# Group norm and linear attention: two row groups on each DMA queue, every output taken out by VectorE, statistics in chunks of 10 and 6

## The diff under test

SyncE now stores and loads row groups 0 and 1 of each part, ScalarE row groups 2 and 3, and a load waits only for the store of its own row group. ScalarE's load of the last part stands after its `vk_copies`; its other loads stand in its program one part behind its stores. Chunks 8, 10 and 12 are taken out by VectorE like the others. The batches of the statistics hold chunks 0 to 9 and 10 to 15. VectorE makes its two copies of `VK` ahead of the statistics of chunks 14 and 15, and TensorE projects two chunks before each of the two averages of the second batch. The load of `bv` is issued earlier, and VectorE waits for it only before its first `VK`.

```diff
-    BATCH = 8
-    BATCHES = G // BATCH
+    BOUNDS = (0, 10, G)
+    BATCHES = len(BOUNDS) - 1
-    BY_ACT = (8, 10, 12)
@@ the two queues
+        def load_part(eng, p, c, r):
+            at_least(eng, s_y[c][r], (p - 1) * 16)
+            eng.dma_start(part(p, c, r), rows(x_v, p, c, r)).then_inc(s_x[p % 2][c], 16)
+        def store_part(eng, p, c, r):
+            eng.dma_start(rows(out_v, p, c, r), part(p, c, r)).then_inc(s_y[c][r], 16)
@@ sync
-            for p in range(1, IMAGES - 1):
+            for p in range(IMAGES):
                 for c in range(PARTS):
-                    sp.wait_ge(s_y[c], p * R * 16)
-                    load(p + 1, c, (0, 2, 1, 3))
+                    results_done(sp, p, c)
+                    for r in (0, 1):
+                        store_part(sp, p, c, r)
+                    if p + 2 < IMAGES:
+                        for r in (0, 1):
+                            load_part(sp, p + 2, c, r)
@@ scalar, per image
                 if not first:
                     vk_copies(p - 1)
+                    load(p, PARTS - 1)
                 if not tail:
                     mean_taken(p, 1)
+                if stores:
+                    store(p - 1, 0)
+                if not tail:
                     variance_taken(p, 1)
-                if stores:
-                    store(p - 1, 0, (2, 0, 3, 1))
-                if not tail:
                     shifts_taken(p)
                 if stores:
-                    store(p - 1, 1, (2, 0, 3, 1))
+                    load(p + 1, 0)
+                    store(p - 1, 1)
                 if not tail:
                     bias_taken(p)
-                    ksum_taken(p)
                     k_out(p, 0, 0)
                     k_out(p, 0, 1)
+                    ksum_taken(p)
                     kT_taken(p, 0, 0)
...
                 if not tail:
                     kT_taken(p, 1, 1)
                     q_out(p)
                 if stores:
-                    store(p - 1, PARTS - 1, (2, 0, 3, 1))
+                    load(p + 1, PARTS - 2)
+                    store(p - 1, PARTS - 1)
@@ tensor, per image
                     if not tail:
-                        if u == 0:
-                            mean_product(p, 1)
-                        if u == 1:
-                            variance_product(p, 1)
...
                         for g in range(EARLY + 2 * u, EARLY + 2 * u + 2):
                             project(p, 0, g)
+                        if u == 0:
+                            mean_product(p, 1)
+                        if u == 1:
+                            variance_product(p, 1)
...
-                    if not first:
+                    if not first and v < FOURS - 1:
                         output(p - 1, SLOTS0 + 2 + 2 * v)
                 if not tail:
                     transpose_k(p, 1, 0)
+                if not first:
+                    output(p - 1, G - 2)
@@ vector
             def result(p, g):
-                if by_act(p, g):
-                    return
...
-            dve.wait_ge(s_small, 4 * 16)
...
-                    for g in range(LEFT + 1, G - 1):
+                    for g in range(LEFT + 1, G - 2):
                         statistics(p, g)
                 if not first:
                     vk_copies(p - 1)
                 if not tail:
-                    statistics(p, G - 1)
+                    for g in range(G - 2, G):
+                        statistics(p, g)
```

More of the change, by code:

```diff
@@ L88, in bass_groupnorm_linear_attention @@
         kmean = sb("kmean", [P, 1])
-        minus_half = sb("minus_half", [P, BATCH])
+        minus_half = sb("minus_half", [P, G])
         bn = sb("bn", [P, G, HALVES, 6])
@@ L124, in bass_groupnorm_linear_attention @@
         s_x = [[sem(f"s_x{i}_{g}") for g in range(PARTS)] for i in range(2)]
-        s_y = [sem(f"s_y{g}") for g in range(PARTS)]
+        s_y = [[sem(f"s_y{g}_{r}") for r in range(R)] for g in range(PARTS)]
         s_memset = sem("s_memset")
@@ L160, in bass_groupnorm_linear_attention @@
         s_done = sem("s_done")
-        s_tmp = sem("s_tmp")
-        s_sum = sem("s_sum")
         block = ctx.enter_context(nc.Block())
@@ L196, in batch, with width @@
         def batch(b):
-            return slice(b * BATCH, (b + 1) * BATCH)
+            return slice(BOUNDS[b], BOUNDS[b + 1])
+        def width(b):
+            return BOUNDS[b + 1] - BOUNDS[b]
         def out_banks(p, g):
@@ L203, in out_banks @@
             return ps_ring[:, :, :]
[L205 to L212, removed]
-            if by_act(p, g):
-                eng.wait_ge(s_tmp, acts_before(p, g + 1))
-            else:
-                eng.wait_ge(s_done, p * G + g + 1 - acts_before(p, g + 1))
         def results_done(eng, p, c):
-            eng.wait_ge(s_done, p * G + (c + 1) * PART - acts_before(p, (c + 1) * PART))
-            at_least(eng, s_sum, acts_before(p, (c + 1) * PART))
+            eng.wait_ge(s_done, p * G + (c + 1) * PART)
         def out_depth(p):
@@ L237, in _ @@
             sp.dma_start(W_nat[D:P, :], Wk).then_inc(s_weights, 16)
-            def load(p, c, groups):
-                for r in groups:
-                    sp.dma_start(part(p, c, r), rows(x_v, p, c, r)).then_inc(s_x[p % 2][c], 16)
             for c in range(PARTS):
-                load(0, c, (0, 1))
+                for r in (0, 1):
+                    load_part(sp, 0, c, r)
                 if c == 1:
@@ L250, in _ @@
                             .then_inc(s_small, 16)
+                    sp.dma_start(bv_all[:, :], bv.rearrange("(a n) -> a n", a=1).to_broadcast([P, C]))\
+                        .then_inc(s_small, 16)
             sp.wait_ge(s_x[0][PARTS - 3], R * 16)
             sp.dma_start(Wv_nat, Wv.rearrange("(o p) c -> p o c", p=P)).then_inc(s_wv, 16)
-            sp.dma_start(bv_all[:, :], bv.rearrange("(a n) -> a n", a=1).to_broadcast([P, C])).then_inc(s_small, 16)
             for c in range(PARTS):
@@ L257, in _ @@
                     sp.wait_ge(s_wc, 2 + CC)
-                load(1, c, (0, 2, 1, 3))
-            for p in range(1, IMAGES - 1):
+                for r in (0, 2, 1, 3):
+                    load_part(sp, 1, c, r)
+            for p in range(IMAGES):
                 for c in range(PARTS):
-                    sp.wait_ge(s_y[c], p * R * 16)
-                    load(p + 1, c, (0, 2, 1, 3))
-            for c in range(PARTS):
[L267 to L271, removed]
+                    results_done(sp, p, c)
+                    for r in (0, 1):
+                        store_part(sp, p, c, r)
+                    if p + 2 < IMAGES:
+                        for r in (0, 1):
+                            load_part(sp, p + 2, c, r)
+            for c in range(PARTS):
+                for r in range(R):
+                    sp.wait_ge(s_y[c][r], IMAGES * 16)
         @block.gpsimd
@@ L299, in deviations @@
                 spreads = bn[:, batch(b), :, 2::3]
-                neg = neg_mean[p % 2][:, batch(b)].unsqueeze(2).broadcast_to([P, BATCH, PIECES])
+                neg = neg_mean[p % 2][:, batch(b)].unsqueeze(2).broadcast_to([P, width(b), PIECES])
                 d, d2, e = dev[:, batch(b), :], dev2[:, batch(b), :], e2[:, batch(b), :]
@@ L325, in fold @@
                 pool.wait_ge(s_taken, MISC["var", p, b] + 1)
-                nc.gpsimd.tensor_tensor(a, gvar[:, batch(b)], minus_half[:, :], ALU.pow).then_inc(s_pow, 1)
+                nc.gpsimd.tensor_tensor(a, gvar[:, batch(b)], minus_half[:, batch(b)], ALU.pow).then_inc(s_pow, 1)
                 pool.wait_ge(s_pow, p * BATCHES + b + 1)
@@ L330, in fold @@
                     at_least(pool, s_proj, R * half_no(p, 0))
-                for g in range(b * BATCH, (b + 1) * BATCH):
+                for g in range(BOUNDS[b], BOUNDS[b + 1]):
                     nc.gpsimd.tensor_scalar(W_fold[:, g, :], W_four[:, g, :], scale_a[p % 2][:, g:g + 1], 1.0,
@@ L354, in residual @@
                                         ALU.mult, ALU.add).then_inc(s_res, 1)
[L356 to L361, removed]
             def ksum_times_beta(p):
@@ L394, in _ @@
                         residual(p - 1, g)
-                    for g in range(G):
-                        if by_act(p - 1, g):
-                            add_taken(p - 1, g)
                 if p + 1 < IMAGES:
@@ L406, in mean_taken @@
                 act.wait_ge(s_misc, MISC["mean", p, b] + 1)
-                nc.scalar.activation(neg_mean[p % 2][:, batch(b)], ps_misc[:, 0:BATCH], ACT.Copy, scale=-1.0)\
+                nc.scalar.activation(neg_mean[p % 2][:, batch(b)], ps_misc[:, 0:width(b)], ACT.Copy, scale=-1.0)\
                     .then_inc(s_taken, 1)
@@ L411, in variance_taken @@
                 act.wait_ge(s_misc, MISC["var", p, b] + 1)
-                nc.scalar.activation(gvar[:, batch(b)], ps_misc[:, 0:BATCH], ACT.Copy, bias=EPS).then_inc(s_taken, 1)
+                nc.scalar.activation(gvar[:, batch(b)], ps_misc[:, 0:width(b)], ACT.Copy, bias=EPS).then_inc(s_taken, 1)
```

(69 more changed lines are left out.)

## The computation

```python
xn  = group_norm(x, groups=32, eps=1e-5)           # without weights
q   = einsum('bcn,dc->bdn', xn, Wq) + bq
k   = einsum('bcn,dc->bdn', xn, Wk) + bk
v   = einsum('bcn,oc->bon', xn, Wv) + bv
vk  = einsum('bcn,bdn->bcd', v, k)
out = x + gamma * einsum('bcd,bdn->bcn', vk, q) + xn
```

## The kernel as it stood

| what | value |
| --- | --- |
| median of three runs (lowest to highest) | 1382.13 us (1372.98 to 1386.03) |
| the profiled execution: its time, its span | 1380.4 us, 1378.7 us |
| PE busy | 1185.3 us (86%) |
| DVE busy | 930.3 us (67%) |
| POOL busy | 646.7 us (47%) |
| ACT busy | 291.4 us (21%) |
| DMA moved | 271.69 MB, mean 197 GB/s |
| mean granted TensorE clock | 0.961 |
| DVE busy in 640-650, 650-660, 660-670, 670-680 us | 7.32, 8.30, 7.83, 9.97 us |
| PE busy in the same four stretches | 10.00, 10.00, 8.95, 7.92 us |
| PE waited for `VK` from DVE before the first output of an image | 51.6 us in 15 waits, longest 5.4 us |
| granted clock in 680-690 and in 690-700 us | 1.00, 0.66 |

### Profiler output for the unedited kernel

One profiled execution on the slowest core, in us unless ns is written; L12 is line 12 of the kernel. 1 busy time (PEld: TensorE's weight loads), 2 busy tenths in 40 slices (PEclk: granted clock), 3 DMA queues, 4 the chain that ended last, 5 costly groups with the idle time before them and its releaser, 6 DMA issues.

```text
span 1378.7 us, 25377 instructions
## 1 busy us (share of the span) xinstructions
PE 1185.3 (86%) x10260; PEld 418.6 (30%) x10260; DVE 930.3 (67%) x1139; ACT 291.4 (21%) x579; POOL 646.7 (47%) x1002
## 2 busy tenths in 40 slices
PE   0798989899997988979889897988979889898995
PEld 0333323232332323223232332323323232332321
DVE  4377675858767585776858768585675857758555
ACT  3122112222121222112212122221212221122220
POOL 1308264452734536255462744526345362644524
PEclk9899999999999999989999999999999999999998
DMA  9923857758575784847858576684757858577356
GB/s 244 229 62 111 245 163 225 235 154 250 167 233 176 214 254 132 248 142 218 260 151 247 147 236 199 185 267 129 244 154 214 252 137 256 150 238 221 93 153 244
DMA packets 83172, 271.69 MB, mean 197 GB/s; under 512 B 16752, under 2 KB 16752, under 8 KB 83056
## 3 DMA queue, kind: packets, MB, share of 16 engines
q1 hardware_dynamic: 42096, 135.82, 35.1%
q10 hardware_dynamic: 40960, 134.25, 31.3%
HBM read 135.79 MB, written 134.22 MB: 196 GB/s over the span
## 4 chain that ended last, share of the span: by engine, by line
PE 64%; DMA 14%; DVE 8%; issue 5%; ACT 4%; SPq 2%; POOL 1%; ACTq 1%; DVEq 0%; POOLq 0%
PE ps_p L638 32%; PE ps_ring L706 16%; PE ps_S L664 10%; DMA X<-in_x_dram 7%; DMA out_dram<-X 7%; DVE bn L814 3%; DVE xT L827 3%; ACT k_rows L463 3%; PE ps_misc L649 2%; SPq L241 2%; ACTq L502 1%; PE ps_misc L618 1%; ACT q_rows L468 1%; PE ps_misc L600 1%; DVE VK L844 1%
## 5 line engine op out<-in xcount | busy, mean ns | idle before, releaser
L638 PE MATMUL ps_p<-X,W_fold 32*128 32x512 f32 x4096 | 523.6, 636 | 12.1 <-POOL W_fold L332 12.1
L861 DVE TENSOR_TENSOR X<-ps_ring,X 128x1024 f32<-128x1024 f32 x201 | 245.2, 1220 | 310.0 <-PE ps_ring L706 309.8
L814 DVE BATCH_NORM_STATS2 bn<-X 128x6 f32<-128x512 f32 x512 | 319.5, 675 | 68.6 <-DMA X<-in_x_dram 60.8
L706 PE MATMUL ps_ring<-q_rows,VK 64*32 64x512 f32 x3936 | 279.0, 624 | 51.8 <-DVE VK L844 51.6
L827 DVE STREAM_TRANSPOSE xT<-X 128x1024 f32<-128x1024 f32 x256 | 303.0, 1218 | 11.7 <-PE ps_S L664 11.7
L353 POOL TENSOR_SCALAR X<-X,scale_a,beta 128x1024 f32<-128x1024 f32 x256 | 302.9, 1207 | 14.8 <-issue 14.8
L664 PE MATMUL ps_S<-xT,kT 128*64 128x512 f32 x1024 | 258.4, 610 | 38.6 <-DVE xT L827 27.5
L638 PEld LDWEIGHTS ps_p<-X,W_fold 32*128 32x128 f32 x4096 | 198.8, 193 | 250.7 <-issue 229.7
L360 POOL TENSOR_TENSOR X<-k_rows,X 128x1024 f32<-128x1024 f32 x45 | 105.9, 2353 | 252.4 <-ACT k_rows L492 252.4
L706 PEld LDWEIGHTS ps_ring<-q_rows,VK 64*32 64x32 f32 x3936 | 45.7, 106 | 240.5 <-issue 153.8
L326 POOL TENSOR_TENSOR scale_a<-gvar,minus_half 128x8 f32<-128x8 f32 x32 | 52.8, 1648 | 131.8 <-ACT gvar L412 131.8
(11 more groups left out here) (73 smaller groups left out, 469.7 us busy)
## 6 DMA issues: line engine op xcount, KB each, us to landing
X<-in_x_dram SPq DMA_DIRECT2D x496, 256.0 KB, 5.2
out_dram<-X ACTq DMA_DIRECT2D x496, 256.0 KB, 4.7
X<-in_x_dram ACTq DMA_DIRECT2D x16, 256.0 KB, 12.3
out_dram<-X SPq DMA_DIRECT2D x16, 256.0 KB, 5.2
X<-in_L_conv_Wv_dram SPq DMA_DIRECT2D x1, 1024.0 KB, 7.5
bv_all<-in_L_conv_bv_dram SPq DMA_DIRECT2D x1, 256.0 KB, 8.0
X<-in_L_conv_Wq_dram SPq DMA_DIRECT2D x1, 128.0 KB, 3.9
X<-in_L_conv_Wk_dram SPq DMA_DIRECT2D x1, 128.0 KB, 6.0
```

Of the source, the lines that this page charges most:

```text
L638: mm = nc.tensor.matmul(ps_p[:, r, :], W_fold[r * Q:(r + 1) * Q, g, :], X[p % 2][r * Q:(r + 1) * Q, g, h * TN:(h + 1) * TN], start=(g == 0 ...
L706: nc.tensor.matmul(banks[r * Q:(r + 1) * Q, h, :], VK[h * D:(h + 1) * D, g * Q:(g + 1) * Q], q_rows[p % 2][h * D:(h + 1) * D, r, :], start ...
L814: last = nc.vector.bn_stats(bn[:, g, h, :], X[p % 2][:, g, h * TN:(h + 1) * TN])
L861: nc.vector.tensor_tensor(y, out_banks(p, g), y, ALU.add).then_inc(s_done, 1)
```

## Measured

Slower: a run takes 1.9% more time than it did.

The changed kernel takes 1405.06 us (median of four runs, 1404.72 to 1411.37) against 1381.85 us of the kernel before (1372.98 to 1386.03): a ratio of 1.0186 with a 95% interval of 1.0145 to 1.0227. It is slower by 1.9%, above the forecast range of 1345 to 1404 us.

A forecast was written before the change was run, and what follows sets the result against it. TensorE was taken to bound the kernel inside an image, with a chain of waits at each border; 0.7 - 1.0 + 0.5 = 0.2 us gained per image, 3 us in 16, plus 6 us made 9 us: 1373 us, range 1345 to 1404 us.

The forecast's parts named there:

- the late load: Border between images: ScalarE's half of the last part lands about 694 us instead of 690; second output still 0.7 us sooner.
- the first output no longer waits for the last load: Border between images: VK copied at about 688 us, first output and two projections before the average, hiding some 3 us.
- 0.5 us from the k rows: Per image: k rows no longer stand behind the copy of the k sum or GpSimd's additions, 0.5 us gained.
- 1.0 us per image for three more outputs on VectorE: VectorE's outputs: 3.7 us more per image, mostly absorbed by about 4 us of gaps; 1.0 us delays last transposes and VK.
- 6 us at the start: First image: most of VectorE's 7.2 us wait for bv goes, counted as 6 us gained.
- The counter-case of the prediction: All four extra microseconds of VectorE reach VK and the late load behind it: 2.5 us more lost per image, 1413 us.

## Review

### Why the prediction was wrong, and what it had right

**The main cause.** The kernel became slower because ScalarE's load of the last part of an image stands behind ScalarE's `VK` copy, which waits for TensorE's product: VectorE then idles 3.54 us for that load, and TensorE 3.21 us for the sums of the statistics. Changing only the order of those two, on the same queue, gives 1329.51 us in place of 1405.06 us: 0.9623 of the kernel before instead of 1.0186, so the late load costs 0.0563 x 1382 = 78 us, against an outcome of 23 us. Giving the load to SyncE's queue gives 1327.3 us. What else was changed is together a gain of 3.8%. Per image the stretch from the first output to the second shrinks from 7.02 to 3.76 us and the next six outputs from 25.19 to 23.43 us, 5.0 us x 15 = 75 us.

It is the larger of two causes. The other is VectorE, which in the new order is too slow for its three more outputs: with only those given back to ScalarE and GpSimd, and the load still late, the kernel took 1367.78 us, 37 us less. Either of the two mended alone makes the change a gain.

The Trainium skill, "DMA: Bandwidth & Descriptors", section "Anatomy of one DMA — SWDGE (gpsimd) path", says that a wait on a semaphore is done by the sequencer that issues the transfer, not by the DMA engines. The page says it of transfers that GpSimd issues; ScalarE's queue here agrees: the load went out at 700.22 us, at the `VK` copy of 700.17 us, though by the delay of 5.7 us from store to load in the swapped kernel its place was free at about 694 us (688.3 + 5.7, an estimate).

**Right: the first output no longer waits for the last load.** The prediction gave some 3 us for it. From the product that transposes the sum to the first output 9.83 us became 6.64 us. That order alone, put into the kernel before, gave 1352.64 us.

**Seen but not priced: the late load.** The prediction had the half part issued after the copies, landing 4 us later in the repetition, with 0.7 us still gained per image at the second output. In sign that was right: from the transposing product to the second output 15.35 us became 13.66 us, a gain of 1.7 us, as the load landed 4.5 us after its issue (700.22 to 704.71 us) and not 5.2. It failed in two ways. It compared the late load only with the old chain, which had its own wait of 3.7 us, and never with the same change without it, so it did not see that the load ate a gain of 5 us per image. And it let TensorE go on at full clock: after the wait of 3.21 us the granted clock in 708 to 711 us is 0.56, most of it at the 1.2 GHz level, and the second output takes 1.96 us instead of 1.09. The six outputs from there on take 25.19 us at a mean granted clock of 0.93, with the load in time 23.43 us at 1.00. TensorE's idle time in that stretch differs by only 0.2 us (1.7 and 1.5), so the clock accounts for the 1.8 us (0.07 x 25.19).

**Right for itself, and outweighed: 0.5 us from the k rows.** The prediction gained 0.5 us per image because ScalarE's k rows no longer stand behind its copy of the k sum or behind GpSimd's additions. TensorE's wait there fell from 29.6 us to 23.1 us in all, 0.4 us per image. But the stretch from the second output to output 7, in which it lies, grew by 1.0 us, from 24.18 to 25.19 us, by the clock behind the late load; with the load in time it is 0.75 us shorter than before. So of the 1.2 us per image that the prediction counted as gained up to output 7 (0.7 + 0.5), 0.7 us were there: 39.53 us became 38.85 us.

**Wrong: 1.0 us per image for three more outputs on VectorE.** The prediction held that gaps of about 4 us would absorb most of 3.7 us. (The table of the kernel before leaves 6.6 us of gaps in those 40 us.) In the old order they absorb all of it: with the outputs alone given to VectorE the stretch from output 7 to output 15 stays at 30.95 us and the time is 1380.77 us. What it left out is that the same change puts the statistics of a third chunk into two of VectorE's rounds (a round is what it does for two outputs) and moves output 14 behind two transposes and chunk 9. VectorE's outputs 9 and 11 in the changed kernel:

```profile
657.65 1.23 DVE L843 TENSOR_TENSOR X<-ps_ring,X 128x1024 f32<-128x1024 f32 x1
...
666.31 1.21 DVE L843 TENSOR_TENSOR X<-ps_ring,X 128x1024 f32<-128x1024 f32 x1
```

The round takes 8.66 us, against TensorE's 7.55 us, and the next product into `ps_ring` has to wait; the worst is output 15:

```profile
667.57 1.09 PE L685 MATMUL ps_ring<-q_rows,VK 64*32 64x512 f32 x16 [0.79 <-DVE X L843]
...
675.99 1.09 PE L685 MATMUL ps_ring<-q_rows,VK 64*32 64x512 f32 x16 [0.20 <-DVE X L843]
...
680.72 1.22 DVE L843 TENSOR_TENSOR X<-ps_ring,X 128x1024 f32<-128x1024 f32 x1
...
681.99 1.96 PE L685 MATMUL ps_ring<-q_rows,VK 64*32 64x512 f32 x16 [2.58 <-DVE X L843]
```

The term was 2.9 us in each image that has a next one (2.6 us in the mean of 15) instead of 1.0. The stretch behind it, from output 15 to the next transposing product, did not grow (12.04 us before, 11.91 us after), but it could have shrunk: with the three outputs back on ScalarE it took 10.3 us in nine of fourteen images. The mean granted clock in it was 0.83 in the changed kernel, behind the wait of 2.58 us, and 1.00 before. With the old batches and order, and all outputs on VectorE, the stretch from output 7 to output 15 was 30.95 us again, but the kernel took 1400.62 us, since the wait for folded weights rose from 19.2 to 36.0 us and the clock was lower after it. So this loss is real, and with the load late it is tied to a gain of nearly its size from the batches of 10 and 6.

**Too large: 6 us at the start.** The wait of 7.2 us for `bv` is gone, but the transposing product of the first image comes only 2.9 us sooner. Up to there TensorE waited for `msum` 26.9 us in two waits before, the longer 20.4 us, and 26.0 us in one wait after: the first batch now needs ten chunks, and that took back what the second no longer costs. Even the 2.9 us cannot be credited to `bv`. The granted clock of the kernel before was 0.96 in its first 50 us and 0.88 and 0.83 in the next two stretches of 10 us, that of the changed kernel 1.00; and the same product came at 104.3 us in the trace of the kernel before with all outputs on VectorE, whose start is the old one, and at 105.1 us in that of the changed kernel with the load ahead, whose start is the new one.

**The sum.** Predicted was 0.2 us gained per image and 6 us at the start, 1373 us. Measured were, per image, 1.7 us gained up to the second output (predicted 0.7), 1.0 lost up to output 7 (predicted 0.5 gained), 2.6 lost up to output 15 (predicted 1.0 lost) and 0.1 gained up to the next image: 1.8 us lost, and 2.9 us gained at the start. The steps that failed are thus the full clock behind the late load and the price of VectorE's longer round, 1.5 and 1.6 us per image, and 3 us at the start. The counter-case of the prediction, VectorE's extra time reaching `VK` with the load behind it, at 1413 us, was close to the measured time by luck: neither the stretch from output 15 to the transposing product nor the one from there to the first output, in which `VK` is made, grew.

**Not settled.** TensorE waits 0.79 and 0.20 us before outputs 12 and 14, behind the rounds with a third chunk, and 2.58 us before output 15. With the three outputs back on ScalarE 1.95 us of the 2.9 us go and about 1 us stays. How the 2.58 us divide between the longer rounds and output 14's place was not taken apart; no run combined the load in time with ScalarE's three outputs.

### What to carry to other kernels

When an engine both computes and issues transfers, ask of each load on whose result the instruction before it waits: a transfer that could go at once should stand ahead of it, and here two swapped lines were worth 5%. After a wait of TensorE, price the stretch behind it too: here the clock it was granted there cost 1.8 us per image. Price a doubtful term against the change without it, not only against the kernel before. Compare the length of a round on each engine where buffers are handed over in turn (7.55 us against 8.66 us here); a busy share does not tell whether more work fits: VectorE was 73 to 100% busy before, and its three more outputs cost nothing in one order and 37 us in the other.

### What the runs showed of the hardware

The clock after a wait of TensorE is not the same each time. In the kernel with the load ahead of the `VK` copy, the stretch behind a wait of 2.6 us, for VectorE to take out output 14, was granted full clock in one image and half in the next: busy time of PE, PEld, DVE, ACT and POOL, then granted clock, DMA share and GB/s:

```profile
172.70:176.00 3.30, 3.25 (x28) 1.30 (x30) 3.02 (x3) 0.38 (x2) 1.20 (x5) 1.00 0.54 154
176.00:183.00 7.00, 6.04 (x30) 1.46 (x26) 6.24 (x8) 3.13 (x4) 3.51 (x6) 1.00 0.95 293
...
250.70:254.00 3.30, 3.27 (x20) 1.02 (x22) 2.15 (x2) 0.18 (x1) 0.40 (x2) 0.50 0.45 153
254.00:263.40 9.40, 8.39 (x38) 2.69 (x34) 7.21 (x9) 3.33 (x4) 4.31 (x10) 0.86 0.87 225
```

From output 15 to the transposing product of the next image that made 10.30 us in the one and 12.71 us in the other. The drop to the 1.2 GHz level came after the same wait and the same instructions. Over the fourteen images that have a next one, the stretch took 10.3 us three times and 11.6, 12.7 or 13.2 us in the others, so the clock cost up to 2.9 us behind a wait of 2.6 us, and not always.

SyncE's queue and ScalarE's queue were equal for the last part: 1327.3 us and 1329.51 us, 0.9596 (0.9566 to 0.9627) and 0.9623 (0.9595 to 0.9651) of before. The Trainium skill, "DMA: Bandwidth & Descriptors", section "Issuing engines are not separate DMA queues", says that issuing from several engines at once saves only the time on the sequencer that it takes to issue, and the two runs agree.
